# Second node pass of a four-layer graph network: norm columns computed once for two steps, result tiles first on ScalarE, one scaling tile moved from GpSimd to VectorE

### Which function is being tuned?

```python
# layer 2, on every node
prompts = jax.nn.relu(readout @ W1 + b1) @ W2 + b2
x = _layernorm(x + (x + prompts))
# layer 3, on every node (aggregated is 0 where no edge comes in)
update_input = jnp.concatenate([node_state, aggregated, global_nodes], axis=-1)
delta = _mlp(update_input, upd_w1, upd_b1, upd_w2, upd_b2)
x = node_state + delta
mu = jnp.mean(x, axis=-1, keepdims=True)
var = jnp.mean(jnp.square(x - mu), axis=-1, keepdims=True)
x = (x - mu) * jax.lax.rsqrt(var + LN_EPS) * ln_gamma + ln_beta
x = _layernorm(node_state + x)
```

### Which lines change?

The norms' column operations run in every second step, on 24 columns (12 of each of two steps): in even steps the variance, root, inverse root and shift, in odd steps the sums from the statistics. The columns are held for two steps, in two buffers. Because they come later, the uses of the second and third norm move back and the pass gets 3 more steps at its end (`LAST` 15 to 18). On ScalarE the four result tiles come first in a step instead of last; they let GpSimd's y5 go on by a semaphore of their own. On GpSimd one tile of the second norm is scaled in place of two, and VectorE scales three in place of two; beta is added after that scaling, and the row index is copied for two steps at once. On VectorE y4 comes before y2. TensorE's instructions stay, with x3 turned, its product and the update product one step later.

```diff
-            stats_p = small(C * 6).rearrange("p (c s) -> p c s", s=6)
-            gap_p, gap2_p, inverse_p = (small(C) for _ in range(3))
-            mean2_p = [small(K) for _ in range(2)]
+            stats_p = small(2 * C * 6).rearrange("p (c s) -> p c s", s=6)
+            stats_at = [stats_p[:, q * C:(q + 1) * C, :] for q in range(2)]
+            gap_p, gap2_p, inverse_p = (small(2 * C) for _ in range(3))
+            early_p = small(2 * K)
             gamma_p = small(P)
-            HALF = K // 2
+
+
+            n_odd = sb("nb_odd_stats", [P, 2 * C, 2])
+            n_gap, n_spread, n_var, n_root, n_product, n_factor = (
+                sb(f"nb_{n}", [P, 2 * C]) for n in ("gap", "spread", "var_sum", "root_of", "product", "factor"))
+            n_rstd = [sb(f"nb_rstd{i}", [P, 2 * C]) for i in range(2)]
+            n_shift = [sb(f"nb_shift{i}", [P, 2 * K]) for i in range(2)]
+            n_mean2 = sb("nb_mean2", [P, 2 * K])
+            last_of = [slice(q * C + 2 * K, (q + 1) * C) for q in range(2)]
+
+            def made(u):
+
+                return (u // 2 - (u + 1) % 2) % 2
+
+            def column(u, at, k):
+
+                c = (u + 1) % 2 * C + at * K + k
+                return n_rstd[made(u)][:, c:c + 1]
+
+            def shift_column(u, k):
+                c = (u + 1) % 2 * K + k
+                return n_shift[made(u)][:, c:c + 1]
+
+            ON_DVE = 3
...
-            LAST = 15
+            LAST = 18
...
-                               [(6, x3, load_rows(tables[2])), (15, res, load_rows(out)),
+                               [(7, x3, load_rows(tables[2])), (18, res, load_rows(out)),
...
-                        if on(8):
-                            pool.tensor_tensor(x3b[(u - 8) % 4], x3[(u - 8) % 4], wide["beta"][:], ALU.add)
-                        if not isinstance(t, int) or t < NODE_GROUPS:
-                            pool.tensor_copy(index_now[0][:, u:u + 1], dst_index[:, bass.ds(t, 1)]).then_inc(indexed, 1)
-                            copies[0] += 1
-                        if on(11):
-                            for k in range(HALF, K):
-                                last = pool.tensor_scalar(tiles(n4)[k], tiles(y4[(u - 11) % 4])[k],
-                                                          rstd[(u - 1) % 2][:, K + k:K + k + 1], zero_col[:], ALU.mult,
-                                                          ALU.add)
-                            last.then_inc(normed, ALL)
+                        live = not isinstance(t, int) or t < NODE_GROUPS
+                        if live and u % 2 == 0:
+                            pool.tensor_copy(index_now[0][:, u:u + 2],
+                                             dst_index[:, bass.ds(t, 2)]).then_inc(indexed, 2)
+                            copies[0] += 2
+                        if on(13):
+                            pool.tensor_scalar(n4[:], tiles(y4[(u - 13) % 4])[ON_DVE], column(u, 1, ON_DVE),
+                                               zero_col[:], ALU.mult, ALU.add).then_inc(normed, ALL)
                         else:
                             pool.sem_inc(normed, ALL)
-                        if not isinstance(t, int) or t < NODE_GROUPS:
-                            pool.wait_ge(indexed, copies[0] + copies[1])
-                            pool.sem_inc(pool_checked, 1)
+                        if on(10):
+                            pool.tensor_tensor(x3b[(u - 10) % 4], x3[(u - 10) % 4], wide["beta"][:],
+                                               ALU.add).then_inc(x3_biased, ALL)
+                        else:
+                            pool.sem_inc(x3_biased, ALL)
+                        if on(13):
+                            pool.wait_ge(normed, due + ALL)
+                            pool.tensor_tensor(tiles(scaled_n)[ON_DVE], n4[:], wide["gamma"][:, 0:P],
+                                               ALU.mult).then_inc(scaled, ALL)
+                        else:
+                            pool.sem_inc(scaled, ALL)
+                        if live:
+                            if u % 2 == 0:
+                                pool.wait_ge(indexed, copies[0] + copies[1])
+                                pool.sem_inc(pool_checked, 1)
                             pool.indirect_dma_start(
                                 out=tiles(dst_rows)[u], out_offset=None, in_=readout,
                                 in_offset=bass.IndirectOffsetOnAxis(ap=index_now[0][:, u:u + 1],
                                                                     axis=0)).then_inc(gathered.add(u % 2), 16)
-                        if on(11):
-                            pool.wait_ge(normed, due + ALL)
-                            pool.tensor_tensor(scaled_n[:, HALF * P:], n4[:, HALF * P:], wide["gamma"][:, HALF * P:],
-                                               ALU.mult).then_inc(scaled, ALL)
-                        else:
-                            pool.sem_inc(scaled, ALL)
                         gathered.wait(pool, (u - 1) % 2)
                         pool.sem_inc(pool_checked, 1)
-                        if on(11):
-                            pool.wait_ge(half_scaled, due + ALL)
+                        if on(13):
+                            pool.wait_ge(part_scaled, due + ALL)
                             pool.wait_ge(scaled, due + ALL)
-
-                            pool.tensor_tensor(y5[(u - 11) % 4], scaled_n, x3b[(u - 11) % 4],
+                            pool.wait_ge(y5_read, due + ALL)
+                            pool.sem_inc(pool_checked, 1)
+                            pool.tensor_tensor(y5[(u - 13) % 4], scaled_n, x3b[(u - 13) % 4],
                                                ALU.add).then_inc(step_done[u % 2], 2)
                         else:
...
+                        if on(17):
+                            for k in range(K):
+                                last = act.activation(tiles(res[(u - 17) % 4])[k], tiles(y5[(u - 17) % 4])[k],
+                                                      ACT.Identity, bias=shift_column(u, k), scale=column(u, 2, k))
+                            last.then_inc(y5_read, ALL)
+                        else:
+                            act.sem_inc(y5_read, ALL)
                         if on(0):
                             act.wait_ge(readt_out, t + ALL)
                             act.activation(readt[u % 2], b_readt[:], ACT.Copy)
-                        if on(6):
+                        if on(7):
                             act.wait_ge(x3t_out, t + ALL)
                             act.activation(x3t[u % 2], b_x3t[:], ACT.Copy)
-                        act.wait_ge(var_ready, t + ALL)
-                        act.activation(root[:], var[0][:], ACT.Sqrt).then_inc(root_ready, ALL)
-                        if on(5):
+                        if u % 2 == 0:
+                            act.wait_ge(var_ready, t + ALL)
+                            act.activation(n_root[:], n_var[:], ACT.Sqrt).then_inc(root_ready, 2 * ALL)
+                        if on(6):
                             act.wait_ge(x3_read, t + ALL)
+                            act.wait_ge(x3_biased, t + ALL)
+                            act.sem_inc(act_waited, 1)
                             for k in range(K):
-                                act.activation(tiles(x3[(u - 5) % 4])[k], tiles(y2[(u - 5) % 4])[k], ACT.Copy,
-                                               scale=rstd[(u - 1) % 2][:, k:k + 1])
+                                act.activation(tiles(x3[(u - 6) % 4])[k], tiles(y2[(u - 6) % 4])[k], ACT.Copy,
+                                               scale=column(u, 0, k))
                         if on(1):
                             act.wait_ge(act1_out, t + ALL)
                             act.activation(act1[u % 2][0:H, :], b_act1[0:H, :], ACT.Relu, bias=col["b1"][:])
-                        if on(7):
+                        if on(8):
                             act.wait_ge(u_out, t + ALL)
-                            act.activation(h3[u % 2], b_u[:], ACT.Relu, bias=col["upd_c_node"][:])
-                        act.wait_ge(shift_ready, t + ALL)
-                        act.sem_inc(act_waited, 1)
-                        if on(14):
-                            for k in range(K):
-                                c = 2 * K + k
-                                last = act.activation(tiles(res[(u - 14) % 4])[k], tiles(y5[(u - 14) % 4])[k],
-                                                      ACT.Identity, bias=shift[:, k:k + 1],
-                                                      scale=rstd[(u - 1) % 2][:, c:c + 1])
-                            last.then_inc(step_done[u % 2], 2)
+                            act.activation(h3[u % 2], b_u[:], ACT.Relu,
+                                           bias=col["upd_c_node"][:]).then_inc(step_done[u % 2], 2)
                         else:
...
                     def body(t, u, on):
+                        def stat(buf, at):
```

(128 more changed lines are left out.)

### Where does the old version spend its time?

How to read it: one execution, slowest core, us unless ns; L and a number is a source line. 1 busy time by engine, 2 the same in 40 slices (tenths; PEclk the granted TensorE clock), 3 DMA queues, 4 the chain that set the end, 5 groups by cost and what they waited for, 6 DMA issues and landing times. The chain is left out here.

```text
span 4109.5 us, 80619 instructions
## 1 busy us (share of the span) xinstructions
PE 3093.3 (75%) x17271; PEld 2146.1 (52%) x17271; DVE 3234.3 (79%) x13930; ACT 2696.8 (66%) x6825; POOL 2827.4 (69%) x3058
## 2 busy tenths in 40 slices
PE   2777777677488567678777688888888887699883
PEld 2777777544222134457666455555555555355442
DVE  5999999788544489866666499999989999599887
ACT  2999999766355335522222388888888887477663
POOL 3555555166677336657777488888888888667776
PEclk9999999898799789978888699999999999799996
DMA  4888888699688489855554455555555554555541
GB/s 140 292 293 293 291 293 294 207 315 314 203 291 279 145 258 319 259 124 109 109 108 74 117 195 196 196 200 201 197 188 201 197 195 159 161 163 166 147 140 45
DMA packets 577622, 829.27 MB, mean 202 GB/s; under 512 B 97371, under 2 KB 300425, under 8 KB 577494
## 3 DMA queue, kind: packets, MB, share of 16 engines
q1 hardware_dynamic: 499094, 716.87, 52.3%
q0 software_dynamic: 78400, 111.04, 11.2%
HBM read 445.33 MB, written 386.98 MB: 203 GB/s over the span
## 5 line engine op out<-in xcount | busy, mean ns | idle before, releaser
L588 PE MATMUL bank<-ident,arena 128*128 128x128 f32 (+1 forms) x4508 | 678.9, 294 | 702.7 <-ACT arena L927 150.6
L588 PEld LDWEIGHTS bank<-ident,arena 128*128 128x128 f32 (+1 forms) x4508 | 517.3, 147 | 976.0 <-issue 183.1
L707 POOL DMA_INDIRECT state<-arena,put_now x343 | 380.3, 1109 | 342.2 <-DVE l1c_shift L1796 127.6
L901 ACT ACTIVATE arena<-arena,na_shift,na_rstd 128x128 f32<-128x128 f32 x1274 | 510.1, 480 | 23.0 <-POOLq L879 12.5
L683 POOL DMA_INDIRECT arena<-state,index_now x392 | 416.4, 1062 | 144.3 <-issue 111.2
L1192 DVE BATCH_NORM_STATS2 bank<-arena 128x6 f32<-128x128 f32 x2352 | 501.9, 281 | 0.1
L874 POOL DMA_INDIRECT arena<-in_x_dram,index_now x392 | 372.8, 951 | 174.7 <-issue 94.8
L716 POOL DMA_INDIRECT readout<-arena,add_now x196 | 321.6, 1641 | 112.3 <-DMA readout<-arena,add_now 67.2
L1165 ACT ACTIVATE arena<-arena,shift,rstd 128x128 f32<-128x128 f32 x784 | 321.2, 485 | 0.0
L940 DVE BATCH_NORM_STATS2 na_stats<-arena 128x6 f32<-128x128 f32 x1568 | 320.8, 277 | 0.0
L1081 POOL TENSOR_TENSOR arena<-arena,n_beta 128x512 f32<-128x512 f32 x196 | 250.3, 1277 | 73.0 <-DVE rstd L1241 56.7
(11 more groups left out here) (328 smaller groups left out, 8266.5 us busy)
## 6 DMA issues: line engine op xcount, KB each, us to landing
state<-arena SPq DMA_DIRECT2D x196, 512.0 KB
readout<-zeros SPq DMA_DIRECT2D x198, 256.0 KB, 2.4
arena<-in_x_dram SPq DMA_DIRECT2D x98, 512.0 KB, 4.9
arena<-readout SPq DMA_DIRECT2D x196, 256.0 KB
arena<-state SPq DMA_DIRECT2D x196, 256.0 KB
state<-arena SPq DMA_DIRECT2D x196, 256.0 KB, 3.0
out_dram<-arena SPq DMA_DIRECT2D x196, 256.0 KB, 3.0
arena<-goes_on SPq DMA_DIRECT2D x147, 256.0 KB, 4.2
```

Of the source, the lines that this page charges most:

```text
L588: last = pe.transpose(to[0:width, k * P:(k + 1) * P], of[:, k * width:(k + 1) * width], ident[:])
L707: pool.indirect_dma_start(out=to_table, out_offset=bass.IndirectOffsetOnAxis(ap=put_now[u % 4][:, k:k + 1], axis=0), in_=from_ring[(u - at ...
L901: return act.activation(tiles_of(to)[k], tiles_of(of)[k], ACT.Identity, bias=shifts[(u - 1) % 2][:, c:c + 1], scale=n_rstd[(u - 1) % 2][:, ...
```

### How long did it take before?

| | |
|---|---|
| profiled execution, its own time | 4111.21 us |
| span of the trace | 4109.5 us |
| granted TensorE clock, whole span | 0.927 |
| VectorE in 3100 to 3150 us | 46.20 of 50 us |
| GpSimd in 3100 to 3150 us | 44.47 of 50 us |
| TensorE in 3100 to 3150 us | 43.58 of 50 us, granted clock 1.00 |
| ScalarE in 3100 to 3150 us | 43.22 of 50 us |
| DMA in 3100 to 3150 us | 0.60 of the engines' time |
| x3b on GpSimd (L1081), first and last start | 2331.3 and 3492.8 us, 196 of them |

### Did it help?

Run time stayed within half a per cent, down by 0.16%.

The kernel after the change takes 4105.95 us (median of 16 runs, 4093.0 to 4107.86), the kernel before, over 16 runs beside it, 4113.36 us (4103.56 to 4116.92): a ratio of 0.9984, with a 95% interval from 0.9977 to 0.999. It is faster, by 7.4 us; the prediction had 20 us less than the 4113.64 us that were known. The 0.16% lie within the 0.2% to which it gave a chance of 0.15, against 0.74 for more than that. The profiled execution took 4102.48 us, with a span of 4100.7 us and a granted clock of 0.930.

The account below looks back on a forecast made before the run. VectorE was taken to bound the step: 0.8 us saved less 0.51 for tiles leaves 0.3 us per two steps, 27 us in all; less some 10 us for further steps, plus a few us elsewhere, it gave 4093 us, range 4068 to 4112.

Parts of the forecast that it names:

- VectorE as the bound: Whole step: VectorE sets it at 5.93 us with hardly a gap but the drains; TensorE would allow about 5.1 us.
- The third tile: VectorE's scaling of the second norm: 0.26 us per tile, so two more tiles cost 0.51 us in two steps.
- The column operations: VectorE, two steps: eight operations 0.64 us, a drain, second copy and second reciprocal 0.2, less 0.01 per wider one: 0.8 us saved.
- The operations' own price: VectorE's column operations: starts 0.16 us apart for two, so 0.08 us each.
- A drain: VectorE: a drain leaves about 0.08 us behind y4; seven drains in two steps where there were eight.
- Even and odd steps: VectorE's step lengths: even near 5.98 us, odd near 5.55, about 5.78 on average, as column work is uneven.
- The further steps: Three more, partly empty steps: about 4 us each, less what fewer full steps save, some 10 us net cost.
- Results first on ScalarE: ScalarE no longer waits for the transposes at the step's start; with GpSimd's lost tile, a few us gained.
- 27 us for 180 full steps: Full steps of the pass: 0.15 us saved per step, 27 us over some 180 steps.
- The strongest way to the other side: Even steps wait 0.3 us or more for ScalarE's square root: gain gone, about 4124 us; slower overall had chance 0.11.

### Why was the prediction right in its direction and more than twice too large?

**What set the result.** VectorE sets the steps, and the change does two things to it that nearly cancel: the column operations, run for two steps at once, save about 0.68 us in two steps, and two more scaled tiles cost 0.52 of them. What is left, 0.16 us in two steps (11.92 to 11.76 us), is all that the steps gain. That the tile is the price is shown from both sides: with the tile put back on GpSimd the changed kernel takes 4062.0 us instead of 4106.0, and with the tile alone moved to VectorE the kernel before takes 4158.9 us instead of 4110.5 beside it. The relief of GpSimd was not worth this price: afterwards it idled more than 1 us in front of each step, and with the tile put back it held the odd steps at 5.47 us, still less than the 5.64 us with the tile moved.

**VectorE as the bound: right.** TensorE, ScalarE and GpSimd all wait for VectorE's last operation, in even and odd steps alike. The third tile cost what two starts in the trace had told, 0.26 us: three take 0.78 us from start to start in either kernel, and with the tile alone moved the step grew from 5.96 to 6.22 us.

**The column operations: the step that failed.** The prediction put the saving at 0.8 us in two steps: 0.08 us for each of eight operations fewer and 0.2 us for a drain, the second copy and the second reciprocal, less 0.01 us for each operation made wider. Nine became wider, so these terms add up to 0.75 us and not to 0.8. Measured is 0.68 us: the 0.16 us gained (11.92 - 11.76) and the 0.52 us of the tiles. Because the tiles take 0.52 of it, this error of a seventh in one term became an error of a half in the difference: 0.16 us instead of 0.3.

As far as the distances between starts tell, the largest part is the reciprocal, of which the prediction counted one fewer in two steps. Before the change VectorE's timeline has:

```profile
3006.36 0.22 DVE L1225 RECIPROCAL bank<-root 128x12 f32<-128x12 f32 x1
3006.49 0.81 DVE L1192 BATCH_NORM_STATS2 bank<-arena 128x6 f32<-128x128 f32 x4
3007.38 0.17 DVE L1229 TENSOR_TENSOR product<-var,bank 128x12 f32<-128x12 f32 x1
3007.46 0.87 DVE L1192 BATCH_NORM_STATS2 bank<-arena 128x6 f32<-128x128 f32 x4
3008.42 0.17 DVE L1233 SCALAR_TENSOR_TENSOR factor<-product,bank 128x12 f32<-128x12 f32 x1
```

The statistics began 0.13 us after the reciprocal, and the drain stood behind them (behind a drain the next operation starts only after the one before has ended, here 0.08 us later: the statistics end at 3007.30 us, the product starts at 3007.38). Now the reciprocal has 24 columns, a drain right behind it, and 0.36 us to the next start, so one costs more than two had (0.26). With the drain moved, in even steps, from behind the reciprocal to behind the statistics that follow it, that distance fell to 0.21 us, but the step lost only 0.05 us and the kernel took 4097.7 us: the drain is paid at either place, and the wider reciprocal is dearer by itself. The loop's return adds to it: every fourth step VectorE idles 0.32 us there after the change and 0.23 before, 0.05 us in two steps.

The operations' own price was read well. They last 0.15 to 0.18 us and start 0.08 us apart, where no drain stands between them. A drain was read too small, by the 0.08 us between the end of one operation and the next start: from start to start it costs 0.16 to 0.18 us, as four statistics before the change take 0.78 us to the next start without one (3005.58 to 3006.36) and 0.96 with one (3007.46 to 3008.42). The Trainium skill, "VectorE: DVE Perf Modes", section "Rules for kernel authors", advises for chained operations to reduce their number rather than the semaphores; the trace agrees in direction, at 0.08 us for each.

**Even and odd steps: the right picture, wrong sizes.** Forecast were 5.98 and 5.55 us; measured are 6.12 and 5.64, or 5.53 where the loop doesn't return.

**The further steps: overrated in cost.** Three steps more at the end of the pass were to cost 10 us net. The traces have 9 us more at the end (67.9 to 76.6 us, and 67.3 to 76.5 in the second traces), and 3 to 7 us less at the beginning, in its first 20 steps, which are only partly filled: 4 us net on average.

**Results first on ScalarE: not an extra, but a condition.** The prediction said that ScalarE comes off the path and counted a few us for it, as if that were added to VectorE's sum. Before the change ScalarE waited 0.84 us for the transposes in each step (147.9 us over 176) and ended its work together with VectorE: its last tile ended at 3009.24 us, VectorE's last operation at 3009.28. A shorter VectorE alone would have met that chain. With the results put back behind the copies of the transposes the odd steps stay at 5.79 us instead of 5.64, held by ScalarE, and the kernel takes 4116.5 us, more than before the change. The 10.6 us between the two (12 by the ratios to the kernel before) are what the order on ScalarE allows.

**From the pass to the kernel.** The prediction had 27 us for 180 full steps. The 176 full steps got 17 us shorter, 14 of them at 0.08 us a step and 3 by a shorter stall near 3027 us; with the 4 us that the ends cost the pass got 13 us shorter, over two traces of each kernel. In the stall GpSimd begins a row gather 2 to 3 us late, and the more than 1 us that it idles per step in the changed kernel takes up a part of that. The prediction did not count on these 3 us; they are luck. What of the change shortens the stall is not separated: it was 2.5 us with the tile alone moved and 1.4 us with it put back. The medians differ by 7.4 us, and the ratio's interval is 4 to 9.5 us. The missing 5 us lie in passes that the change doesn't touch: all of them together varied between 2872 and 2887 us over eight traces, two of each kernel and one of each of the four trials. The last pass was 2 to 4 us longer in both traces of the changed kernel; with the tile put back it was 586.4 us, as before. Whether a few us belong to the change there stays open.

**The strongest way to the other side**, a wait of the even steps for ScalarE's square root, didn't come: the root ended at 3013.11 us, 0.68 us before VectorE's reciprocal started (3013.79), and the reciprocal followed the statistics before it without a wait.

### What carries over to other kernels?

When a change saves on the engine that sets the step and at the same time moves work to it, price both in starts per instruction and treat the two as separate changes; here one half alone gave 48 us and the other took some 40 to 44 of it away again. Before moving work off an engine look at what it waits for, not at how busy it is: GpSimd at 44.47 of 50 us did not set the steps, and moving one of its tiles to VectorE, with nothing else changed, made the kernel 48 us slower. And an engine that idles at the start of each step and then runs to its end is a second bound, however low its busy share; putting work that needs nothing of this step first is what lets the step get shorter.

### What did the runs show of the hardware that was not expected?

- A reciprocal grows with its columns more than the other small operations do: 0.22 us for 12 columns and 0.29 for 24, against 0.17 and 0.18 us for the variance. The Trainium skill, "VectorE: DVE Perf Modes", section "Walkthrough: the 8-slice pipeline in each mode", says that a reciprocal is divided iteratively, with a repeat count of 8. The trace agrees in direction, with 0.07 us for 12 more columns where the variance needs 0.01.
- A drain costs about twice the gap that it leaves: 0.16 to 0.18 us from start to start, with 0.09 us between the end of the last statistics and the next start. Moved to a place where work overlaps it isn't free: behind the four statistics that follow the reciprocal the distance to the next start grew from 0.79 to 0.88 us.
- At the return of the loop, in every fourth step, VectorE idles 0.23 us before and 0.32 after the change, where it idles some 0.1 us between other steps.
- In each of the eight traces one place near 3000 us stalls, by 4.5 and 3.2 us in the kernel before, 2.5 with the tile alone, 1.4 with it back on GpSimd, and 0.7 to 0.8 in the others. GpSimd starts a row gather there after 1.8 to 3.1 us in which it waits for nothing that the profile shows; the cause was not tried. In the kernel before TensorE idled 3.2 us behind it, and its granted clock was 0.50 (1.2 GHz) from 3029 to 3034 us, so that one late gather cost two steps; in the changed kernel it idled 1.7 us and the clock stayed at 1.00.
